# Two cross attentions: six key tiles of five more groups enter the value product as rounded pieces

### What is the reference?

```python
# layer 0: keys and values from context and latents; 4 key/value heads, 8 query heads on each
q = (latents @ Wq).reshape(b, q_len, N_KV_HEADS, N_GROUPS, HEAD_DIM)
k = (hidden_states @ Wk).reshape(b, kv_len, N_KV_HEADS, HEAD_DIM)
v = (hidden_states @ Wv).reshape(b, kv_len, N_KV_HEADS, HEAD_DIM)
scores = jnp.einsum('bqhgd,bkhd->bhgqk', q, k) * scale
attn = jax.nn.softmax(scores, axis=-1)
out = jnp.einsum('bhgqk,bkhd->bqhgd', attn, v)
return out.reshape(b, q_len, N_HEADS * HEAD_DIM) @ Wo
# layer 1: the same form with biases, 8 key/value heads, 4 query heads on each, keys from the context alone
```

### What does the change do?

Group 5 of layer 0 and groups 0, 2, 4 and 6 of layer 1 become mixed: the key tiles 3, 5, 7, 9, 11 and 13 get the HI, LO and three-pass product of the rounded groups, three steps behind their exponential, and the other tiles keep the plain product. For those six value tiles ZHI (ScalarE) and ZLO (GpSimd) make pieces in four portions at the steps 3, 6, 9 and 12. Where the next group is a rounded one, the high piece is written over the half of `values` that the VLO of this group has just read, and ZHI waits for that VLO. Where it isn't, the three slots of rounded exponentials lie in `v_lo`. `value_tiles`, which VHI and VLO use, gives portions of four tiles.

```diff
--- before.py
+++ after.py
@@ -146,6 +146,7 @@
         h = g + 1
         ahead = h < GROUPS
         rounded = g in ROUNDED[layer]
+        pieces = range(tiles) if rounded else MIXED_TILES if g in MIXED[layer] else ()
         new_keys = ahead and h % per_kv == 0
         new_values = ahead and h % per_pair == 0
         next_values = list(range(value_steps)) if new_values else []
@@ -170,7 +171,7 @@
                 plan += [("S", h, k)]
             if i < tiles:
                 plan += [("EXP", g, i)]
-            if rounded and 1 <= i <= tiles:
+            if i - 1 in pieces:
                 plan += [("HI", g, i - 1)]
             if scored:
                 plan += [("KEEP", h, k)]
@@ -178,6 +179,8 @@
                 plan += [("SUB", g, i + 1)]
             if (h in ROUNDED[1] if layer else g == 1) and i % 3 == 2 and i // 3 < chunks:
                 plan += [("VHI", h, i // 3), ("VLO", h, i // 3)]
+            if g in MIXED[layer] and i in (3, 6, 9, 12):
+                plan += [("ZHI", g, i // 3 - 1), ("ZLO", g, i // 3 - 1)]
             if i == 1:
                 plan += held_back
             if not ahead and POOL_TILES + 1 < i < tiles:
@@ -188,9 +191,11 @@
                 plan += [("MAX", h, k)]
             if 1 <= i <= tiles:
                 plan += [("SUM", g, i - 1)] if ahead or i <= POOL_TILES else []
-                plan += [("LO", g, i - 1)] if rounded else [("PV", g, i - 1)]
-            if rounded and 3 <= i:
+                plan += [("LO", g, i - 1)] if i - 1 in pieces else []
+            if i - 3 in pieces:
                 plan += [("PV", g, i - 3)]
+            if 1 <= i <= tiles and i - 1 not in pieces:
+                plan += [("PV", g, i - 1)]
             if g and 1 <= i <= 4:
                 plan += [("WO", g - 1, i - 1)] if i > 2 else []
                 plan += [("XADD", g - 1, i - 1)]
@@ -242,6 +247,8 @@
     "LO": {"lo": 1},
     "VHI": {"hi": 1},
     "VLO": {"lo": 1},
+    "ZHI": {"hi": 1},
+    "ZLO": {"lo": 1},
     "PV": {"pv": 1},
     "HOLD": {"held": 1},
     "SUMT": {"work": 1, "e_turned": 1},
@@ -255,10 +262,12 @@
 
 
 ROUNDED = ((3,), (1, 3, 5))
+MIXED = ((5,), (0, 2, 4, 6))
+MIXED_TILES = (3, 5, 7, 9, 11, 13)
 ROUNDED_VALUE_STEPS = (2, 5, 7, 9, 11, 13, 15, 17, 19)
 STEPS = {
-    "piece_steps": [("x_hi", 82), ("s_hs_ready", 16)],
-    "rest_steps": [("x_lo", 82), ("s_skip", 16)],
+    "piece_steps": [("x_hi", 132), ("s_hs_ready", 16)],
+    "rest_steps": [("x_lo", 132), ("s_skip", 16)],
     "pe_steps": [("m_latent", 1), ("m_aT_full", 2), ("e_means", 1), ("e_logits", 1), ("e_chosen", 1),
                  ("s_dt_full", 1), ("s_cb_full", 2), ("f_logits", 1), ("f_rT_full", 1), ("f_scales", 2),
                  ("f_out_full", 2)],
@@ -366,6 +375,7 @@
         p_lo = place("p_lo", [P, SLOTS, 512], F32R, at=scores_base)
         v_hi = place("v_hi", [P, 17, P], F32R, at=attn_base + 17 * 256 * 4)
         v_lo = place("v_lo", [P, 17, P], F32R, at=attn_base + 17 * 384 * 4)
+        rounded_values = place("rounded_values", [P, 17, 256], F32R, at=attn_base)
         p_hi = place("p_hi", [P, 4, P], F32R, at=pt_base)
         p_hi1 = place("p_hi1", [P, 4, P], F32R, at=wk_base - 2048)
         p_hi2 = place("p_hi2", [P, 4, P], F32R, at=norm_base)
@@ -580,6 +590,8 @@
                 self.plan = attention_plan(layer, self.tiles, self.per_kv, self.per_pair)
                 self.Wq, self.Wo = a[f"Wq{layer}"], a[f"Wo{layer}"]
                 self.before = before.totals() if before else {}
+                self.products = [self.unit(e) for e in self.plan if e[0] == "PV"]
+                self.rounded = [self.unit(e) for e in self.plan if e[0] == "HI"]
                 self.x_bank = {}
                 items = sum(by * self.before.get(kind, 0) for kind, by in ITEMS.items())
                 self.slot_before = [(items + RING - 1 - s) // RING for s in range(RING)]
@@ -618,11 +630,27 @@
 
                 return OUT_BANKS[e[1] % 2] if e[2] == 0 and e[1] < GROUPS - 1 else self.work_bank(t)
 
+            def product_done(self, u):
+
+                return self.sem("pv"), self.before.get("pv", 0) + self.products.index(u) + 1
+
             def rounded_slot(self, u):
 
+                n = self.rounded.index(u) % 3
+                g = u // self.tiles
+                if g in MIXED[self.layer] and g + 1 not in ROUNDED[self.layer]:
+                    return v_lo[:, 4 * n:4 * n + 4, :]
                 if self.layer == 0:
-                    return (p_hi, p_hi1, p_hi2)[u % 3][:]
-                return (p_hi, ctx_hi[:, :, CTX:KMAX], ctx_lo[:, :, CTX:KMAX])[u % 3][:]
+                    return (p_hi, p_hi1, p_hi2)[n][:]
+                return (p_hi, ctx_hi[:, :, CTX:KMAX], ctx_lo[:, :, CTX:KMAX])[n][:]
+
+            def mixed_hi(self, g):
+
+                return rounded_values[:, :, P:2 * P] if g + 1 in ROUNDED[self.layer] else v_hi[:]
+
+            def mixed_tiles(self, j):
+                mine = [tile for tile in MIXED_TILES if tile // 4 == j]
+                return slice(mine[0], mine[-1] + 1, 2)
 
             def value_tiles(self, j):
                 return slice(4 * j, min(4 * j + 4, self.tiles))
@@ -788,16 +816,18 @@
                         mm.then_inc(self.sem("m_row"), 1)
                     elif kind == "LO":
                         rest_done[self.unit(e)] = t.at("lo") + 1
-                    elif kind == "PV" and e[1] in ROUNDED[self.layer]:
+                    elif kind == "PV" and self.unit(e) in self.rounded:
                         g, tile = e[1:]
                         u = self.unit(e)
+                        v_pair = ((v_hi, v_lo) if g in ROUNDED[self.layer]
+                                  else (self.mixed_hi(g), rounded_values[:, :, 0:P]))
                         pe.wait_ge(self.sem("lo"), rest_done[u])
                         if tile == 0 and g > 1:
                             pe.wait_ge(self.sem("held"), self.before.get("held", 0) + g - 1)
                             pe.wait_ge(self.sem("x_sum"), self.before.get("x_sum", 0) + 4 * (g - 2) + 1)
                         rest = p_lo[:, u % SLOTS, :].rearrange("p (h n) -> p h n", h=4)
                         three_passes(pe, heads_of(banks[:, OUT_BANKS[g % 2], :]),
-                                     [(v_hi[:, tile, :], v_lo[:, tile, :], self.rounded_slot(u), rest)], start=(tile == 0),
+                                     [(v_pair[0][:, tile, :], v_pair[1][:, tile, :], self.rounded_slot(u), rest)], start=(tile == 0),
                                      stop=(tile == self.tiles - 1)).then_inc(self.sem("pv"), 1)
                     elif kind == "PV":
                         g, tile = e[1:]
@@ -899,7 +929,7 @@
                         u = self.unit(e)
                         act.wait_ge(self.sem("s_full"), t.at("s_full"))
                         if u >= SLOTS:
-                            act.wait_ge(self.sem("pv"), self.before.get("pv", 0) + u - SLOTS + 1)
+                            act.wait_ge(*self.product_done(u - SLOTS))
                             act.wait_ge(self.sem("sums"), self.before.get("sums", 0) + u - SLOTS + 1)
                         nc.scalar.activation(scores[:, u % SLOTS, :], banks[:, u % SCORE_BANKS, :],
                                              ACT.Copy).then_inc(self.sem("s_kept"), 1)
@@ -912,9 +942,21 @@
                     elif kind == "HI":
                         u = self.unit(e)
                         act.wait_ge(self.sem("exps"), self.before.get("exps", 0) + u + 1)
-                        if e[2] > 2:
-                            act.wait_ge(self.sem("pv"), self.before.get("pv", 0) + u - 2)
+                        n = self.rounded.index(u)
+                        if n > 2:
+                            act.wait_ge(*self.product_done(self.rounded[n - 3]))
                         nc.scalar.activation(self.rounded_slot(u), heads_of(scores[:, u % SLOTS, :]), ACT.Copy
+                                             ).then_inc(self.sem("hi"), 1)
+                    elif kind == "VLO":
+                        self.halves_read = t.at("lo") + 1
+                    elif kind == "ZHI":
+                        g, j = e[1:]
+                        act.wait_ge(self.sem("v_out"), t.at("v_out"))
+                        if g + 1 in ROUNDED[self.layer]:
+                            act.wait_ge(self.sem("lo"), self.halves_read)
+                        act.wait_ge(self.sem("pv"), self.before.get("pv", 0) + g * self.tiles)
+                        k = self.mixed_tiles(j)
+                        nc.scalar.activation(self.mixed_hi(g)[:, k, :], values[:, k, 0:P], ACT.Copy
                                              ).then_inc(self.sem("hi"), 1)
                     elif kind == "VHI":
                         act.wait_ge(self.sem("v_out"), t.at("v_out"))
@@ -1108,6 +1150,13 @@
                         nc.gpsimd.tensor_tensor(heads_of(p_lo[:, u % SLOTS, :]), heads_of(scores[:, u % SLOTS, :]),
```

(7 more changed lines are left out.)

### Where does the old version spend its time?

The page is one execution under the profiler, slowest core; times in us unless marked ns, Lnnn a source line. Parts: engine busy times, 40 slices in busy tenths (PEclk is TensorE's granted clock), DMA queues, the critical chain, the costliest instruction groups (busy, mean ns, idle before and its releaser), DMA issues.

```text
span 1177.9 us, 17410 instructions
## 1 busy us (share of the span) xinstructions
PE 1142.3 (97%) x5975; PEld 859.1 (73%) x5975; DVE 748.1 (64%) x1371; ACT 646.8 (55%) x1305; POOL 551.0 (47%) x453
## 2 busy tenths in 40 slices
PE   8999999999999898999999999999999989999998
PEld 6966768976664466796788689778965587877875
DVE  5376695457677583447645764575466587887784
ACT  5355564545555373236544645455444478887872
POOL 0054765745556200005673757367645445565561
PEclk9999999999999999999999999999999999999999
DMA  8012032022014763201202120212018297888820
GB/s 298 1 37 72 9 99 72 1 72 63 19 36 150 272 229 118 72 10 55 72 10 63 39 79 10 72 30 70 10 36 293 72 326 270 294 315 281 306 90 10
DMA packets 73328, 130.52 MB, mean 111 GB/s; under 512 B 6279, under 2 KB 17034, under 8 KB 72986
## 3 DMA queue, kind: packets, MB, share of 16 engines
q1 hardware_dynamic: 73242, 129.41, 32.7%
HBM read 129.07 MB, written 0.33 MB: 110 GB/s over the span
## 4 chain that ended last, share of the span: by engine, by line
PE 89%; DVE 5%; ACT 3%; issue 2%; DMA 1%; SPq 0%; POOL 0%; POOLq 0%; DVEq 0%; ACTq 0%
PE banks L812 14%; PE banks L516 14%; PE banks L517 14%; PE banks L518 14%; PE banks L1663 5%; PE banks L834 5%; PE banks L727 5%; PE banks L1720 4%; PE banks L1700 2%; PE banks L1685 1%; PE banks L1686 1%; PE banks L1690 1%; PE banks L1460 1%; PE banks L1477 1%; DVE s_conv L1989 1%
## 5 line engine op out<-in xcount | busy, mean ns | idle before, releaser
L1103 POOL TENSOR_TENSOR total<-total,scores 128x512 f32<-128x512 f32 x239 | 311.3, 1303 | 62.7 <-ACT scores L909 47.2
L1028 DVE TENSOR_TENSOR top<-top,banks 128x512 f32<-128x512 f32 x248 | 170.3, 687 | 212.9 <-ACT scores L904 210.2
L904 ACT ACTIVATE scores<-banks 128x512 f32<-128x512 f32 x264 | 157.2, 595 | 223.1 <-PE banks L518 216.2
L812 PE MATMUL banks<-scores,values 128*128 128x512 f32 x398 | 198.8, 593 | 2.5 <-ACT scores L909 2.5
L909 ACT ACTIVATE scores<-scores 128x512 f32<-128x512 f32 x264 | 165.2, 629 | 56.9 <-DVE scores L1044 54.0
L1044 DVE TENSOR_TENSOR scores<-scores,banks 128x512 f32<-128x512 f32 x264 | 176.2, 679 | 1.5 <-PE banks L786 1.5
L516 PE MATMUL banks<-q_hi,k_hi 128*128 128x512 f32 x264 | 156.9, 594 | 1.9 <-DVE q_lo L938 1.2
L1100 POOL COPY total<-scores 128x512 f32<-128x512 f32 x16 | 9.8, 612 | 236.4 <-ACT scores L909 236.4
L1948 POOL TENSOR_TENSOR gate_lo<-s_w,gate_hi 128x512 fp32r<-128x512 f32 x64 | 93.4, 1492 | 51.1 <-ACT gate_hi L1857 51.1
L516 PE MATMUL banks<-wv_hi,ctx_hi 128*128 128x256 f32 x392 | 112.6, 287 | 1.2 <-DVE wv_lo L938 1.2
L518 PE MATMUL banks<-wv_hi,ctx_lo 128*128 128x256 f32 x392 | 110.9, 283 | 0.0
(11 more groups left out here) (302 smaller groups left out, 2185.4 us busy)
## 6 DMA issues: line engine op xcount, KB each, us to landing
s_w<-s_in SPq DMA_DIRECT2D x36, 1024.0 KB, 6.8
ring<-Wq SPq DMA_DIRECT2D x64, 256.0 KB, 4.3
ring<-Wo SPq DMA_DIRECT2D x64, 256.0 KB, 2.8
s_w<-s_out SPq DMA_DIRECT2D x16, 1024.0 KB, 5.7
m_wo<-m_wo SPq DMA_DIRECT2D x8, 1024.0 KB, 7.5
s_acum<-acum_rows SPq DMA_DIRECT2D x16, 512.0 KB, 6.6
e_w<-e_w SPq DMA_DIRECT2D x6, 1024.0 KB, 11.2
ring<-Wk SPq DMA_DIRECT2D x12, 256.0 KB, 3.9
```

The lines of the kernel that those rows point to most:

```text
L812: pe.matmul(banks[:, OUT_BANKS[g % 2], :], values[:, tile, kv * P:(kv + 1) * P], scores[:, u % SLOTS, :], start=(tile == 0), stop=(tile == ...
L904: nc.scalar.activation(scores[:, u % SLOTS, :], banks[:, u % SCORE_BANKS, :], ACT.Copy).then_inc(self.sem("s_kept"), 1)
L1028: ins = nc.vector.tensor_tensor(top[:], top[:], s, ALU.max)
L1103: ins = nc.gpsimd.tensor_tensor(total[:], total[:], s, ALU.add)
```

### How long did it take before?

| | before |
|---|---|
| time, median of 3 | 1177.65 us (1174.98 to 1179.31) |
| the profiled execution: its time, its span | 1179.72 us, 1177.9 us |
| TensorE matmul (PE) busy | 1142.3 us, 97% |
| TensorE weight load (PEld) busy | 859.1 us, 73% |
| VectorE (DVE) busy | 748.1 us, 64% |
| ScalarE (ACT) busy | 646.8 us, 55% |
| GpSimd (POOL) busy | 551.0 us, 47% |
| chain that ended last: TensorE's share | 89% |

### What was predicted before the run?

TensorE sets the pace in the changed groups, but GpSimd's added work makes it wait in three: three groups at +4.3 us less two at 1.1 us give about +10.7 us, so 1188 us, range 1178 to 1198 us.

### Did it help?

New time over old: 1.0174, so slower.

With the change the kernel takes 1196.84 us, the median of 4 runs (1195.53 to 1198.33), against 1176.32 us for the kernel before beside it (4 runs, 1171.12 to 1179.31). The ratio is 1.0174, with a 95% interval of 1.0148 to 1.0201: the change costs 20.5 us, or 1.7%. The profiled execution took 1195.53 us, with a span of 1193.7 us.

What follows compares the result with a forecast made beforehand.

Steps and rivals of the forecast that it cites:

- The main cause: Groups 0, 2 and 4 of layer 1: GpSimd, also making the next group's value pieces, finishes subtractions late; TensorE waits about 5 us.
- The size in group 2 of layer 1: Group 2, layer 1: TensorE waits about 5 us for tile 13's subtraction, ending near 681 us but wanted near 676; group +4.3 us.
- 24 us: Group 2, layer 1: GpSimd's work from the second value piece, at 656.68 us, to tile 13's subtraction.
- the gain that was set against the wait: Group 2, layer 1: 0.9 us of gains by moved products, counted in when TensorE wants tile 13's subtraction.
- the 4.3 us reckoned: Groups 0, 2 and 4 of layer 1: each takes 4.3 us longer as TensorE waits for GpSimd.
- GpSimd has room: Group 5 of layer 0 and group 6 of layer 1: GpSimd's 19.99 us of 40 plus 10 fits; each gains 1.1 us.
- Each moved product gives back 0.16 to 0.19 us: TensorE, 30 moved products: three rounded passes take about 0.70 us against 0.86 plain; 5 to 6 us if nothing else waits.
- The half microsecond for ScalarE's wait on GpSimd's value pieces: Group 2, layer 1: ScalarE, whose value pieces wait for GpSimd too, may add half a microsecond.
- The rival forecast: All mixed groups: GpSimd's work fits its idle stretches, all 30 tiles gain, about 1172 us; no chance of its own given.

### Why was the prediction right, and where it was not?

The forecast was 1188 us, in a range of 1178 to 1198 us, with 0.78 for slower; the kernel took 1196.84 us, 20.5 us more than before, where 10.7 us more had been forecast.

- **The main cause was named rightly: GpSimd is too late with the rests of the exponentials, and TensorE waits for them.** After the change TensorE waits 17.7 us for this subtraction in the five mixed groups, before it never did. With GpSimd's extra work taken out and TensorE's and ScalarE's left, the kernel took 1177.94 us, 0.18% over the kernel before, where the whole change costs 1.74%: about 18 of the 20.5 us. With the four small subtractions of each group out alone it took 1188.10 us.
- **The size in group 2 of layer 1 was nearly right, with some luck in it.** The forecast had one wait of 5 us, for the rest of tile 13, which GpSimd would end near 681 us, and a group 4.3 us longer. The group became 4.63 us longer (44.95 to 49.58 us), with 4.5 us of waits, but these were three, of 2.19, 1.14 and 1.14 us, for tiles 7, 11 and 13. GpSimd ended the subtraction for tile 13 at 688.11 us; the group began 6.28 us later than before, so on the old scale that is 681.8 us. From the value piece that the forecast started at, GpSimd's work was reckoned at 24 us and took 26.0 us, mostly as some of its operations were slower beside VectorE's (below), and it began 0.8 us earlier than reckoned; so two misses cancelled in part. The group grew by as much as TensorE waited, so no part of the gain that was set against the wait is seen.
- **Groups 0 and 4 of layer 1 lost more than the 4.3 us reckoned: 5.4 and 6.1 us.** In group 0 the waits were 5.0 us. In group 4 they were 4.3 us, and most of the rest is TensorE's clock, below. With group 2 that is 16.2 us for three groups, against 12.9 us.
- **"GpSimd has room" in the other two groups, group 5 of layer 0 and group 6 of layer 1, failed, and this was the step that missed the most.** A gain of 1.1 us each was forecast, and each lost about 2 us (47.19 to 49.14, and 44.92 to 47.01 us); with the change in these two groups alone the kernel was 4.0 us slower. GpSimd was busy only half of the time there before, but it could not use all of its idle time. In layer 0's group each small subtraction for the values that had to wait for ScalarE's rounding held back the work behind it: GpSimd stood idle for 4.20, 3.17 and 1.72 us ahead of three of them, and TensorE's longest wait, 1.53 us, was for the subtraction behind the last. In all TensorE waited 1.8 us in layer 0's group and 2.1 us in layer 1's. Without the small subtractions these waits are gone from both (47.69 and 44.65 us).
- **"Each moved product gives back 0.16 to 0.19 us" was not seen in full, and the late place took most of what was.** Three passes in place of the plain product, both three steps behind the exponential and without any pieces made, took 1174.79 us against 1178.54: 3.8 us for the 30 products by the medians, 5 us by the ratios and 2.5 us by the times of the five changed groups in the profiled executions, where 5 to 6 us had been reckoned. But the late place (three steps behind the exponential in place of one, plain products), which the forecast had as free, costs by itself 4.0 us by the ratio, 2.8 us by the medians and 1.7 us by the groups. So TensorE's part of the change is worth 0.08%, with an interval that holds zero.
- **A wait for VectorE, which the forecast did not have, cost more.** With ScalarE's roundings beside TensorE's part, and no extra work on GpSimd, the ratio to the kernel before goes from 0.9992 to 1.0018, some 3 us, though the two intervals (0.9979 to 1.0005 and 0.9999 to 1.0038) still touch. By the groups it is 3.7 us, of which 3.6 us lie in groups 0, 2 and 4 of layer 1. In each of these TensorE waits 1.0 us for VectorE's running maximum, which stands behind a subtraction for the next weights that took 1.68 to 1.69 us there, and 0.68 to 0.69 us in the kernel before and with TensorE's part alone. So a good part of these 3 us is one slow operation of VectorE and not the length of ScalarE's roundings; it ran beside one of GpSimd's sums, but why it fell so in this kernel was not tested.
- **The half microsecond for ScalarE's wait on GpSimd's value pieces was not there.** The view of ScalarE's waits in group 2 has none for GpSimd.
- The rival forecast, that GpSimd's work fits into its idle stretches and the kernel takes 1172 us, fell on both halves: the work did not fit, and without it the gain was still not there.

GpSimd takes 1.29 us for a subtraction of 128x512 for which VectorE takes 0.69 us. The Trainium skill says on the page "GPSIMD Engine Reference", section "3.1 Elementwise — side-by-side cycle accounting", that an fp32 add of two tensors with 2048 elements takes 1.96 times as long on GpSimd as on VectorE; here, with 512 columns, a subtraction takes 1.87 times as long.

### What carries over to other kernels?

Idle time of an engine that works in order is worth something only in the steps where the new work stands: look for where it lies and what it waits for, not at the busy share, and let an operation that waits for another engine not stand ahead of one that could run. A faster form of a matmul that needs pieces from other engines must be charged with the pieces, with the slack they leave, and with the later place that they force on it. Here 2.5 to 5 us gained on TensorE met 1.7 to 4 us for the place, some 3 us that came with ScalarE's roundings, and 18 us for GpSimd.

### What did the runs show of the hardware that was not expected?

**GpSimd and VectorE slow each other.** In the kernel with the whole change two operations of GpSimd took 1.75 us each (666.58 and 668.29 us) and not 1.29, just where VectorE took 2.68 us for two that read both inputs from SBUF (timeline of VectorE):

```profile
666.20 2.68 DVE L980 TENSOR_TENSOR wv_lo<-ring,wv_hi 128x512 fp32r<-128x512 f32 x2
668.80 0.68 DVE L1086 TENSOR_TENSOR scores<-scores,banks 128x512 f32<-128x512 f32 x1
```

Such an operation alone is 0.68 us. Either engine can be the slow one. In group 2 of the kernel before, a sum of GpSimd that began at 674.98 us took 1.85 us and not 1.29, and VectorE's subtraction for the next weights, which began at 674.99 us, took 0.69 us. With GpSimd's extra work taken out, the sum began at 674.30 us, ahead of the same subtraction at 674.48 us, and this took 1.68 us. With the subtractions for the exponentials moved to VectorE, these took between 0.68 and 1.82 us (view of the tile `p_lo`):

```profile
L986 DVE TENSOR_TENSOR p_lo<-scores,v_lo x12: 682/1028/1820, 303.6 to 923.9; 128x512 fp32r<-128x512 f32 x12
```

while VectorE's operations with one input in a PSUM bank (`scores<-scores,banks`, 264 of them) stayed between 0.67 and 0.69 us. The Trainium skill says on the page "GPSIMD Engine Reference", section "1. Specifications", that GpSimd shares its SBUF interfaces with VectorE and contends with VectorE instructions that have two SBUF inputs. The trace agrees: at most 0.69 us for the 264 with an input in PSUM, up to 1.82 us with both in SBUF.

**A short wait can cost clock too.** Group 4 after the change, TensorE's windows (us, busy us and count, granted clock, DMA share, GB/s):

```profile
777.00:783.00 6.00, 6.00 (x26) 1.00 0.17 44
783.00:786.00 3.00, 1.89 (x7) 1.00 0.30 87
786.00:789.00 3.00, 1.91 (x7) 0.91 0.00 0
789.00:792.00 3.00, 3.00 (x7) 0.52 0.00 0
792.00:795.00 3.00, 3.00 (x15) 1.00 0.00 0
```

TensorE had one wait here, of 2.20 us up to 787.09 us, which lies in both the second and the third stretch. From 789 us the granted clock was 0.52, nearly the lower of its two levels (1.2 of 2.4 GHz), for 3 us. That costs 1.4 us, and group 4 is 1.45 us longer than group 2 with the same work. Group 2 had a wait of 2.19 us ahead of the same tile and kept its clock. The last group of layer 0, which the change does not touch, took 23.44 us before with a clock of 0.95 between 360 and 392 us, and 21.75 us after with 1.00: so single groups of single executions differ by such steps, and the sums over many runs are the ones to go by.
